# Local attention: output projection and residual addition of each tile inside the loop over the tiles

## The diff under test

The output projection of tile o and its addition to y move into turn i = o + 3, behind the value product of that turn. The product goes to bank U instead of M, a tile at a time (128 columns), and waits there for the copy of `oT` and for the bank to be read out. VectorE adds each tile by itself, 128 columns of y, in place of one addition of 512 columns. The steps `("B wo", l)` fall away on all engines, and the turn of y follows the loop.

```diff
                             wqkv = w(f"qkv{l}")
+                            wo = w(f"bwo{l}").rearrange("p (c d) -> p c d", c=PAIRS)
                             settle(S, T, M)
                             for i in range(TILES + 3):
                                 r, u, o = i - 1, i - 2, i - 3
...
                                 if i < TILES:
                                     product(st, ("B v", l, i), [(tile(hT, i), wqkv[:, 1024:1536])], ring=st.U)
+                                if 0 <= o < TILES:
+                                    pe.wait_ge(*st.U.emptied(("B oT", l, o)))
+                                    product(st, ("B wo", l, o), [(st.oT[:, n, o * P:(o + 1) * P], wo[:, n, :]) for n in range(PAIRS)],
+                                            cols=P, ring=st.U)
                                 yield ("B outputs", l, i)
                             settle(st.Q, st.U, st.R)
-                            wo_l = w(f"bwo{l}").rearrange("p (c d) -> p c d", c=PAIRS)
-                            tokens(st, ("B wo", l), lambda t: [(st.oT[:, n, t * P:(t + 1) * P], wo_l[:, n, :]) for n in range(PAIRS)])
-                            yield ("B wo", l)
-                            pe.wait_ge(*M.emptied(("B wo", l)))
                             turn(st, ("B y2", l), lambda t: y[:, t])
...
 # ScalarE
                                 yield ("B outputs", l, i)
-                            yield ("B wo", l)
                             yield ("B y2", l)
...
 # VectorE
                                 yield ("B turns", l, i)
+                                o = i - 3
+                                if 0 <= o < TILES:
+                                    src = made(("B wo", l, o), st.U)
+                                    v.tensor_tensor(y[:, o], src[:, 0:P], y[:, o], ALU.add).then_inc(st.U.empty(("B wo", l, o)), 1)
                                 yield ("B outputs", l, i)
-                            yield ("B wo", l)
-                            add_tokens(("B wo", l), y)
                             yield ("B y2", l)
...
 # GpSimd
-                            yield ("B wo", l)
```

## What the kernel has to compute

```python
def _layer(x, wqkv, qs, ksc, wo, lg, lb, w1, b1, w2, b2):
    h = shift_token(x)
    qkv = h @ wqkv
    ...
    q, k = rotary_xpos(q, k)
    o = local_attention(q, k, v)
    o = o.transpose(0, 2, 1, 3).reshape(b, n, INNER)
    x = x + o @ wo
    h = shift_token(x)
    ...                                  # layer norm, w1, gated gelu
    x = x + h @ w2 + b2
    return x
```

## Where the time went without the edit

| | us |
|---|---|
| time, median of 3 runs | 1310.9 (1308.78 to 1311.49) |
| profiled execution, its own time | 1313.42 |
| its span | 1311.6 |
| PE busy | 1019.3 (78%) |
| DVE busy | 770.9 (59%) |
| ACT busy | 525.8 (40%) |
| POOL busy | 459.1 (35%) |
| granted TensorE clock, mean | 0.886 |

### Its profile

How to read it: one execution, slowest core, us unless ns; L and a number is a source line. 1 busy time by engine, 2 the same in 40 slices (tenths; PEclk the granted TensorE clock), 3 DMA queues, 4 the chain that set the end, 5 groups by cost and what they waited for, 6 DMA issues and landing times. The chain is left out here.

```text
span 1311.6 us, 22230 instructions
## 1 busy us (share of the span) xinstructions
PE 1019.3 (78%) x7903; PEld 640.5 (49%) x7903; DVE 770.9 (59%) x2308; ACT 525.8 (40%) x1482; POOL 459.1 (35%) x577
## 2 busy tenths in 40 slices
PE   4886898789787878963887897789887688961994
PEld 2553565367444423351553565457644433341894
DVE  6877963784444593165886873695344594262343
ACT  1752663465211104710762574376211103720773
POOL 6115621760321102435313831461130101425584
PEclk9998998999878697975998898999988687975998
DMA  5000100300001000016000100210000000013223
GB/s 203 2 2 17 34 10 0 97 22 6 19 0 64 1 1 1 1 71 215 9 10 12 36 13 1 81 34 10 0 19 34 31 1 0 2 67 101 58 67 115
DMA packets 26704, 48.18 MB, mean 37 GB/s; under 512 B 6605, under 2 KB 18001, under 8 KB 25184
## 3 DMA queue, kind: packets, MB, share of 16 engines
q1 hardware_dynamic: 24064, 42.48, 10.3%
q0 software_dynamic: 2528, 4.24, 1.0%
HBM read 31.72 MB, written 8.51 MB: 31 GB/s over the span
## 5 line engine op out<-in xcount | busy, mean ns | idle before, releaser
L671 PE MATMUL ps<-place,hT 128*128 128x512 f32 x224 | 127.2, 676 | 31.5 <-DVE normal L1382 29.4
L1663 POOL TENSOR_SCALAR small<-mv 128x4 f32<-128x4 f32 x32 | 7.3, 229 | 310.8 <-DVE mv L1261 310.8
L1714 POOL TENSOR_TENSOR rn<-rn,mhalf 128x8 f32<-128x8 f32 x64 | 112.7, 1761 | 5.3
L1069 ACT ACTIVATE probs<-probs,nm 128x77 f32<-128x77 f32 x256 | 88.3, 346 | 58.2 <-DVE nm L1353 58.0
L1546 DVE TENSOR_REDUCE region<-ps 128x2 f32<-128x768 f32 (+3 forms) x88 | 91.8, 1121 | 12.5 <-PE ps L948 12.5
L662 PE MATMUL ps<-cs,probs 128*77 128x128 f32 (+1 forms) x512 | 77.0, 281 | 20.2 <-ACT probs L1097 8.4
L662 PEld LDWEIGHTS ps<-cs,probs 128*77 128x77 f32 (+1 forms) x512 | 60.7, 147 | 50.3 <-issue 20.3
L1216 ACT ACTIVATE probs<-ps 128x1024 f32<-128x1024 f32 (+3 forms) x44 | 28.4, 707 | 141.9 <-PE ps L971 141.9
L1558 DVE COPY region<-ps 64x512 f32<-64x512 f32 x32 | 22.0, 689 | 97.8 <-PE ps L984 97.3
L971 PE MATMUL ps<-region 32*128 32x128 f32 (+3 forms) x512 | 75.0, 520 | 2.9 <-DVE region L1548 2.8
L1778 POOL TENSOR_SCALAR_AFFINE_SELECT probs<-probs 128x256 f32<-128x256 f32 x44 | 17.6, 407 | 164.9 <-ACT probs L1216 163.9
(11 more groups left out here) (268 smaller groups left out, 2474.0 us busy)
## 6 DMA issues: line engine op xcount, KB each, us to landing
region<-region SPq DMA_DIRECT2D x56, 130.0 KB, 2.3
place<-weights SPq DMA_DIRECT2D x4, 1668.0 KB, 10.9
region<-down_in SPq DMA_DIRECT2D x2, 2064.0 KB, 8.7
place<-constants SPq DMA_DIRECT2D x2, 2048.0 KB, 8.0
place<-up_in SPq DMA_DIRECT2D x2, 2048.0 KB, 7.9
region<-rows SPq DMA_DIRECT2D x39, 65.0 KB, 1.9
region<-routed SPq DMA_DIRECT2D x8, 256.0 KB, 4.7
wt<-weights SPq DMA_DIRECT2D x2, 640.0 KB, 6.0
```

Of the source, the lines that this page charges most:

```text
L671: last = nc.tensor.matmul(bank[0:rows, 0:cols], lhsT, rhs, start=(i == 0), stop=(i == len(terms) - 1))
L1069: last = nc.scalar.activation(row, row, ACT.Exp, bias=st.nm[:, i % 2, n:n + 1], accum_out=st.sums_of[:, t % 2, 4 * g + n:4 * g + n + 1])
L1714: g.tensor_tensor(rn, rn, mhalf[:, 0:8], ALU.pow).then_inc(st.norms.sem, 1)
```

## On the chip

The kernel now needs 1.2% more time.

| | before | after |
|---|---|---|
| time, median | 1309.98 us (4 runs, 1308.78 to 1311.49) | 1325.8 us (4 runs, 1322.47 to 1326.74) |
| ratio, with 95% interval | | 1.0116 (1.0093 to 1.0138) |
| span of the profiled execution | 1311.6 us | 1324.5 us |

The medians lie 15.8 us apart; by the ratio, the change makes the kernel 15.2 us slower (12.2 to 18.1). The direction was forecast, the size was not: 1317.5 us was predicted, at most 1322.

A forecast was written before the change was run, and what follows sets the result against it. The prediction took TensorE's order of work to bound local attention: 5.5 us moved in plus 1.6 of waits less 5.3 saved gives 1.8 us a layer, 7 us over two layers and two rounds: 1317.5 us, range 1309 to 1322.

The forecast's parts named there:

- What the end gives back: Behind the loop, from the last turn of o to the turn of y: 8.66 us falls to some 3.3, saving 5.3.
- That turns 5 and 6 have no slack: Turns 5 and 6: TensorE runs without idle time before turn 6's scores, so each inserted 1.85 us passes through whole.
- The strongest counter-case: Turns 5 and 6 have 3.7 us of slack; each layer gains 1.9 us, kernel 1303 us; chance of faster 0.2.
- The wait for the bank: Turn 4: the projection waits for the value product's copy out of its bank, some 0.8 us a stream, 1.6 us.
- the size of the inserted work: Turns 4 to 6: 48 records at 0.115 us move in, 1.85 us a turn, 5.5 us in all.

## Looking back

### Why the prediction was right in direction and too small

**The main cause.** The change moves three quarters of the output projection from the end of the layer to turns 4 to 6 of the loop, and puts it in places where TensorE had no idle time and what follows waits for TensorE. There it lengthens the layer by more than it takes off the end. With all four tiles moved to the last turn, and bank, signals and step structure left as changed, the kernel took 1310.73 us, a ratio of 0.9999 to the kernel before, against 1.0116 for the change. A turn is timed from stream 0's first score product, which brings the mask, to the next turn's. At full clock, turn 4 went from 18.42 to 22.23 us, turn 5 from 12.23 to 14.32, and the stretch from there to the transposition of y behind the loop from 19.74 to 16.73. Net: 2.89 us a layer, 11.6 us for two layers in two rounds. VectorE's smaller additions are no part of it: no engine waits for one in the trace, and TensorE's new waits are all for ScalarE.

**What the end gives back: right.** Forecast was that from the last transposition of the outputs to that of y 5.3 us are saved. It went from 8.66 to 3.32 us, 5.34 saved.

**That turns 5 and 6 have no slack: right.** Forecast was that all that follows waits for TensorE there, so that inserted work lengthens the layer whole. With the projections of tiles 1 and 2 left out, turn 5 fell back from 14.32 to 12.24 us and the stretch behind it from 16.73 to 14.44, 2.1 and 2.3 us for records that were priced at 1.85. The strongest counter-case, 3.7 us of slack there and a time of 1303 us, did not hold. TensorE does stand still in turn 6 (0.41, 0.89 and 0.41 us for ScalarE's exponentials), but ahead of the place of insertion. Work put inside these waits costs little: with tile 0 projected there and the others in the last turn, turn 6 grew by 0.4 us for 1.8 us of products, and the kernel took 1302.09 us, ratio 0.9928 (0.9897 to 0.9958).

**The wait for the bank: right.** Some 0.8 us a stream was forecast; the trace has 0.78 us of idle TensorE before each projection of turn 4, for ScalarE's copy of the value product out of the bank that the projection needs. The projection of tile 0 moved one turn later, where the bank is free, shortened the layer by 2.0 us at full clock, and the kernel took 1316.3 us. The Trainium skill's page "Perfetto Trace Analysis", section "Optimization Strategy", says that the same gap repeated on the engine that should be saturated can mean too few buffers for the next tile. The trace agrees: it has eight gaps of 0.78 us, all in front of one bank that already served four kinds of data. A second bank was not tried.

**The step that failed: the size of the inserted work.** The sum had 1.85 us for each of three turns, from 0.115 us a record of a run of 64 records; a tile's projection for one stream is eight records, 0.92 us. In the loop the projection stands alone between other products. From its start to the start of what follows it then took 0.97 to 1.11 us a tile and stream, 1.05 in the mean by what turn 5 grew, not 0.92. With tile 0 projected in turn 5 together with tile 1, two tiles in one go took 1.95 us, so that a tile is 0.90 and what each burst adds some 0.15; what that consists of is not shown. In turn 6 the products that give the outputs, which the projection now splits, also took 2.94 us instead of 2.80. The increments were 3.81, 2.09 and 2.33 (= 5.34 - 3.01). Without turn 4's two waits of 0.78 us that is 2.25, 2.09 and 2.33 for three times 1.85. Together it is 8.23 us against 7.15 forecast: 1.1 us a layer, or 4.3 us in all. With it the sum is 11.6 us, in place of 7. (Four times 1.8 on top of 1310.9 us is 1318.1, 0.6 above the 1317.5 forecast, which is of no weight here.)

**What the sum didn't have: TensorE's clock.** The forecast had no term for it, and gave no reason for that. In the changed kernel TensorE fell to 1.2 GHz for 3.4 us in the last turns of two of the four layers, in both of its traces, each time within 0.4 us of the end of turn 6's third wait for ScalarE. There the stretch takes 18.3 us instead of 16.7, 1.55 us each, 3.1 us an execution. Neither trace of the kernel before has such a spell at that place, and the four kernels with projections placed elsewhere or left out, one trace each, have none either. The Trainium skill's page "TensorE: Matmul & The Clock Gate", section "What's actually happening", says that the clock has these two states and that the throttled one is the default, which activity releases. The traces agree in the two levels. They do not show why TensorE falls below in this order of work and not in those of the others, of which all but the one with products inside the waits have the same three: that stays open, and so does whether two spells an execution is the rule.

11.6 and 3.1 make 14.7 us. The medians differ by 15.8 us at first and by 13.5 us the second time (1324.06 against 1310.55 us), the ratios give 15.2 and 13.0. That this is so close is partly luck. The two profiled executions of the changed kernel are 12.9 and 15.8 us longer than those of the kernel before, while their stretches from turn 4 to the transposition of y are 16.3 and 14.5 us longer: the rest of the program, which the change doesn't touch, differed by 3.4 us the one way and 1.3 the other. The step from 7 to 11.6 us rests on stretches that repeat to 0.05 us; the 3.1 us rest on two traces.

### What to carry to other kernels

Moving work from behind a loop into the loop paid here only where the bottleneck engine was really idle at that very place; a turn with idle time in its middle was no argument for work put at its end. Look for the bracketed waits in the timeline of that engine and put the work inside them, in a buffer that is free just then. And price a moved burst by what it costs when it stands alone, with its change-over: eight records in a run of 64 were 0.92 us here, the same eight by themselves 1.05 on average.

### What the runs showed of the hardware

- A burst of TensorE products between other products cost about 0.15 us more than its share of a long run: 1.05 us for one tile, 1.95 us for two. The timeline shows no wait for another engine there.
- At full clock the stretches of the loop repeated to 0.05 us from layer to layer and from execution to execution (turn 5 of the kernel before: 12.23 to 12.25 us in 8 layers). Where two layers differed by more, one of them held a spell at 1.2 GHz, at 1.6 us each for a spell of 3.4 us.
- Two executions of one kernel can place these spells in different layers: in one trace of the changed kernel those of the last turns lay in layer 0 of both rounds, in the other in layer 1 of both. They need not: in both traces of the kernel before its spells in turn 4 lay in layer 1 of both rounds.
- A part of the program that no edit touched differed by more than the stretches of the loop: from the transposition of y in layer 1 of the first round to turn 3 in the second, the eight traces have 401.3 to 406.4 us.
